# Ones products set between the products of the second z tile, and the first z tile moved ahead

## What was changed

The first z tile moves from behind `project_out(before, 1)` to ahead of `phase1(it, 1)`. The second z tile and eight of the twelve ones products (four for o, four for q) become one function, in which one of o and one of q follow each of the first four z products. The four for k stay at the slot's end.

```diff
-                def kq_sums(it, z_before):
+                def k_sums(it):
...
+                    for i in range(4):
+                        ins = mm(bank[0][:, 4 + i:5 + i], cbuf[:, 0, i // 2, (i % 2) * P:(i % 2 + 1) * P], onesc[:, :],
+                                 start=True, stop=True)
                     ins.then_inc(kq_ss.sem, 1)
...
-                def square_sums(it, z_after):
...
+                def square_sum(it, t):
+                    if not it.live:
+                        return
+                    ins = mm(bank[0][:, 8 + t:9 + t], OS[:, t // 2, (t % 2) * P:(t % 2 + 1) * P], onesc[:, :],
+                             start=True, stop=True)
+                    if t == 3:
+                        ins.then_inc(o_pe.sem, 1)
+
+                def q_sum(it, t):
+                    if not it.live:
+                        return
+                    mm(bank[0][:, t:t + 1], junk[:, t * P:(t + 1) * P], onesc[:, :], start=True, stop=True)
+
+                def z_and_sums(it, before, ahead):
+                    if it.live:
+                        wait(pe, z_ev, it, 1)
+                        if it.at(1).live:
+                            wait(pe, v_cv, it.at(1), 2)
+                        else:
+                            wait(pe, z_ev, it.at(-1), 2)
+                    if before.live:
+                        wait(pe, o_two, before, 2)
+                    if ahead.live:
+                        wait(pe, kq_sq, ahead, 1)
+                        wait(pe, kq_cv, ahead, 2)
+                    steps = [(kc, wh, xh) for kc in range(KC) for wh, xh in ((0, 0), (0, 1), (1, 0))]
+                    for i in range(6):
+                        kc, wh, xh = steps[i]
+                        if it.live:
+                            w = wz[:, wh, :].rearrange("p (a c) -> p a c", a=KC)
+                            ins = mm(bank[1][:, :], w[:, kc, P:2 * P], xnT[:, xh, kc, it.s * 512:(it.s + 1) * 512],
+                                     start=(i == 0), stop=(i == 5))
+                            if i == 5:
+                                ins.then_inc(z_pe.sem, 1)
+                        if i < 4:
+                            square_sum(before, i)
+                            q_sum(ahead, i)
...
                     phase5(it, 0)
+                    z_tile(it, 0)
                     phase1(it, 1)
                     project_out(before, 1)
-                    z_tile(it, 0)
 
                     phase6(it, 0)
                     phase2(it, 1)
                     v_transpose(i1, 1)
-                    z_tile(it, 1)
+                    z_and_sums(it, before, i3)
 
                     phase7(it, 0)
                     phase3(it, 1)
-                    square_sums(before, it)
-                    kq_sums(i3, it)
+                    k_sums(i3)
```

More of the change, by code:

```diff
@@ L686, in _ @@
                 pe.wait_ge(s_pool0, 2)
-                kq_sums(first, Item(-1, 1))
+                pe.wait_ge(kq_sq.sem, 1)
+                pe.wait_ge(kq_cv.sem, 2)
+                for t in range(4):
+                    q_sum(first, t)
+                k_sums(first)
                 pe.wait_ge(s_tg, 1)
```

## The computation

```
q, k, v, z = split(layernorm(x) @ W_qkvz.T)          # q, k, v pass a 4-tap convolution and silu
q, k = q * rsqrt(sum(q*q) + eps), k * rsqrt(sum(k*k) + eps)
for each token t:                                     # state: one 128x128 matrix per value head
    state = state * g_t
    state = state + outer(k_t, b_t * (v_t - k_t @ state))
    o_t = q_t @ state
core = o * rsqrt(mean(o*o) + eps) * (1 + norm_w) * silu(z)
x = x + core @ W_out.T
x = x + experts(layernorm(x))
```

## The kernel as it stood

| | before |
|---|---|
| median of 3 runs | 2374.62 us (2369.07 to 2376.95) |
| the profiled execution | 2379.8 us, its span 2378.1 us |
| PE busy | 2172.9 us (91%) |
| PEld busy (weight loads) | 1578.1 us (66%) |
| DVE busy | 1495.3 us (63%) |
| POOL busy | 1310.8 us (55%) |
| ACT busy | 1248.6 us (53%) |
| mean granted TensorE clock | 0.915 |

### Its profile

One profiled execution on the slowest core, in us unless ns is written; L12 is line 12 of the kernel. 1 busy time (PEld: TensorE's weight loads), 2 busy tenths in 40 slices (PEclk: granted clock), 3 DMA queues, 4 the chain that ended last, 5 costly groups with the idle time before them and its releaser, 6 DMA issues. The chain is left out here.

```text
span 2378.1 us, 42383 instructions
## 1 busy us (share of the span) xinstructions
PE 2172.9 (91%) x13240; PEld 1578.1 (66%) x13240; DVE 1495.3 (63%) x2867; ACT 1248.6 (53%) x2731; POOL 1310.8 (55%) x4301
## 2 busy tenths in 40 slices
PE   4689999999999999999999999999999999985894
PEld 2367767777667767767776776777776676764473
DVE  5566766666677666676676667666667666645211
ACT  3456555555555555555555655565555565532111
POOL 2566566656556655556656655665555665640202
PEclk8799999999999999999999999999999999987997
DMA  2222222222222122222222122222222221113124
GB/s 89 68 59 55 53 52 57 49 61 54 51 59 55 48 54 59 50 59 51 53 52 63 49 55 58 47 56 54 59 50 59 50 57 49 45 21 109 53 86 129
DMA packets 267710, 138.80 MB, mean 58 GB/s; under 512 B 215168, under 2 KB 233568, under 8 KB 267360
## 3 DMA queue, kind: packets, MB, share of 16 engines
q1 hardware_dynamic: 240368, 65.31, 12.4%
q10 hardware_dynamic: 25584, 66.59, 9.9%
q0 software_dynamic: 1536, 4.20, 0.5%
HBM read 110.62 MB, written 25.43 MB: 57 GB/s over the span
## 5 line engine op out<-in xcount | busy, mean ns | idle before, releaser
L1322 POOL TENSOR_TENSOR tmpL<-AL,XL 128x60 f32<-128x60 f32 (+24 forms) x1984 | 561.8, 283 | 613.2 <-DMA AL<-a_blocks 462.7
L1326 POOL TENSOR_TENSOR XL<-XL,tmpL 128x60 f32<-128x60 f32 (+24 forms) x1984 | 581.0, 293 | 155.3
L1066 DVE SCALAR_TENSOR_TENSOR cbuf<-bank,ckq,cbuf 128x510 f32<-128x510 f32 (+2 forms) x384 | 286.7, 747 | 92.7 <-ACT cbuf L808 82.3
L1066 DVE SCALAR_TENSOR_TENSOR cbuf<-bank,cv,cbuf 128x510 f32<-128x510 f32 (+2 forms) x384 | 286.4, 746 | 16.4 <-ACT cbuf L835 5.3
L629 PE MATMUL bank<-wo,zs 128*128 128x256 f32 x1024 | 248.4, 386 | 37.4 <-DVE zs L1131 37.3
L1173 DVE STREAM_TRANSPOSE X<-Y 32x256 f32<-32x256 f32 x192 | 83.3, 434 | 315.1 <-DMA Y<-x_blocks 311.0
L1061 DVE TENSOR_TENSOR AB<-E,bank 128x1024 f32<-128x1024 f32 (+1 forms) x256 | 231.8, 947 | 7.0 <-ACT E L778 5.8
L629 PEld LDWEIGHTS bank<-wo,zs 128*128 128x128 f32 x1024 | 185.7, 191 | 64.5 <-issue 44.1
L852 ACT ACTIVATE zs<-bank 128x512 f32<-128x512 f32 x128 | 76.4, 597 | 244.4 <-PE bank L430 244.4
L808 ACT ACTIVATE cbuf<-bank,ckq 128x512 f32<-128x512 f32 x128 | 88.0, 687 | 214.2 <-PE bank L430 213.3
L430 PE MATMUL bank<-xnT,wz 128*128 128x512 f16 (+1 forms) x816 | 199.4, 381 | 1.0 <-issue 1.0
(11 more groups left out here) (181 smaller groups left out, 4161.3 us busy)
## 6 DMA issues: line engine op xcount, KB each, us to landing
AL<-a_blocks ACTq DMA_DIRECT2D x64, 512.0 KB
GB<-g_rows ACTq DMA_DIRECT2D x63, 512.0 KB, 4.8
a_blocks<-AB SPq DMA_DIRECT2D x256, 32.0 KB, 1.6
x_blocks<-XL SPq DMA_DIRECT2D x64, 128.0 KB, 5.2
Y<-x_blocks SPq DMA_DIRECT2D x256, 32.0 KB, 2.1
AB<-in_W SPq DMA_DIRECT2D x12, 352.0 KB, 3.9
wst<-in_Wkq SPq DMA_DIRECT2D x16, 256.0 KB, 2.8
wst<-in_Wv SPq DMA_DIRECT2D x16, 256.0 KB, 2.5
```

Source lines behind the costliest of these rows:

```text
L1066: ins = v_.scalar_tensor_tensor(out=c, in0=ps[:, :, 0:S - d], scalar=taps[:, 3 - d:4 - d], in1=c, op0=ALU.mult, op1=ALU.add)
L1322: g_.tensor_tensor(t, a_blk[:, j, j + 1:BLK].unsqueeze(1).to_broadcast([P, k, m]), XL[:, r, 0:k, j].unsqueeze(2).to_broadcast([P, k, m]), ...
L1326: ins = g_.tensor_tensor(o, o, t, ALU.subtract)
```

## Forecast, written ahead of the run

TensorE was taken to bound the kernel. Covered waits (about 60 us) plus part of 126 us of clock loss, limited by the ring to 40 to 90 us, were taken as 54 us: 2320 us, range 2278 to 2366.

## Timing with the edit

Change in run time: -3.3%.

The changed kernel takes 2294.57 us (median of 4 runs, 2287.83 to 2302.53), the kernel before beside it 2373.61 us: a ratio of 0.967, 95% interval 0.9634 to 0.9705, or 79 us less.

The account below looks back on a forecast made before the run.

Parts of the forecast that it names:

- main term: TensorE's waits for U32b and zs, covered by the moved first z tile: about 60 us over 64 slots.
- TensorE's two waits: Between 200 and 2000 us, 32.4 us for gated zs and 23.2 us for U32b; both expected to vanish.
- worth about 60 us: Covering both waits with the first z tile, 1.0 us a slot, was to return about 60 us over 64 slots.
- The clock: After the run of twelve the clock falls; a run of four should make falls rarer, returning part of 126 us.
- 126 us: Estimated loss to the lower clock over the 1800 us stretch, about 0.07 x 1800, at mean granted clock 0.93.
- interleaving neither saves nor costs much: Eight ones products placed between z products of the second z tile should change the time little.
- a hidden load paid for by an exposed one: Each ones product loads its own weights; one hidden load is paid for by one z load exposed.
- The ring: Decayed tiles through DMA and GpSimd's inversion to X, 49.3 us; limits the gain to 40 to 90 us.
- 31.5 us a slot: The ring's bound: decayed tiles end 13.7 us into a slot, so two slots need 63.0 us.
- 30.7 us: The ring's bound per slot where the clock doesn't fall, given as about 30.7.
- 0.85 us: Gain per slot taken from the ring's range of 0.6 to 1.4 us: 54 us in all.
- its assumed part: The unspecified part of the 126 us clock loss counted on from shortening the run of twelve to four.

## Review

### Why the prediction was right in its time and wrong in its main term

The main cause of the 79 us is TensorE's clock. Before, the twelve ones products stood in one run of 2.77 us at the end of each slot, and around the end of most of these runs (49 times in 56 slots) the granted clock fell to 1.2 GHz for some microseconds, nearly always without idle time ahead of the fall. In one slot it stood at 0.53 from 1203.90 to 1207.50 us; through the run just ahead, TensorE was busy and at full clock:

```profile
1201.10:1203.90 2.80, 2.80 (x27) 1.00 0.03 6
```

With eight of the twelve taken out of that run, and nothing else changed in TensorE's order, the mean granted clock between 200 and 2000 us rose from 0.93 to 1.00, and the kernel took 2291.69 us, 3.7% less than before, though nothing was interleaved and the first z tile stood at its old place. That is the whole gain, within the intervals. Whether the length of the run counts or its place just ahead of phase 0 is not shown.

- **That TensorE's two waits, for U32b and for the gated z tile (zs), would vanish when the first z tile fills them** was right (55.6 us fell to 0.2 us). **That this is worth about 60 us** is the step that failed. Moving that tile alone brought 1.4% (2350.48 us), and beside the interleaved products it brought nothing: 2287.13 us without it, 2294.57 us with it. The time came back as a wait for X, 67.0 us. With the last 8 of the 31 steps of GpSimd's inversion left out, the move did bring 56 us (2168.63 us with it, 2224.89 us without), so the price was right and the room for it was missing.
- **The clock** was named, but as a part of 126 us that might come back. It was the main term: by the granted clock the loss went from about 2.2 to 0.9 us a slot, and to nearly nothing where the run was cut and the z tile not moved. The 126 us itself was somewhat high, as it counts every product as twice as long at half the clock: with the run cut and nothing else changed, TensorE's busy time fell by 1.8 us a slot, about 100 us over the same 56 slots. The changed kernel doesn't get all of it: waiting for X puts idle time behind the four products that are left, and each of its 24 falls came within or right behind such a wait. With the 8 steps of the inversion left out, its clock from 400 to 1800 us was 1.00.
- **That interleaving neither saves nor costs much** was right for the time (2287.13 us interleaved, 2291.69 us with the eight in one run, the first z tile at its old place in both). Its reason, a hidden load paid for by an exposed one, was off: the stretch took 2.73 us interleaved and 3.00 us in sequence.
- **The ring** from the decayed tiles through DMA and GpSimd's inversion to X was right as the limit, and so was its size: 31.5 us a slot was read from one slot before and 30.7 us estimated for a clock that doesn't fall, without showing from which rows; 30.8 us was measured. After the change the decayed tiles end 12.5 us into a slot (median), not 13.7, and from there to phase 0 two slots later it takes 48.6 us (median): about 61 us for two slots. The ring made the two gains share one room instead of adding up. The sum took 0.85 us of the 0.6 to 1.4 that the ring allows; between 200 and 2000 us 1.37 was measured, near the upper end, because the clock gave more than its assumed part. So 2320 us was forecast and 2294.57 us measured, inside the range. The range held because the ring bounds the gain whichever part fills it; that the time came out inside although the 60 us term gave nothing is in part luck.

On the clock, the Trainium skill's page "TensorE: Matmul & The Clock Gate" (section "HAM oscillation — how this bites in real kernels") has the lower clock come from waits for data in a loop. The changed kernel agrees, as its falls went when the wait for X went. The kernel before differs: its clock stood at 0.93 with only 4.1 us of waits for X, and still at 0.93 with the 8 steps of the inversion left out, while cutting the run of ones products took it to 1.00. Its waits for U32b and zs were not the cause either: they still stood (63.5 us together) where the clock was 1.00. Here the measurement decides: a run of products that each load 128 columns and stream one came ahead of the falls, with no idle time between.

### What to carry to other kernels

Before moving work into a wait, look for the next wait behind it: here a ring through DMA and another engine took back what the covered waits gave, and with that ring shortened the same move was worth 56 us. Look at the granted clock by stretch, not only at busy shares: here a run of twelve products with one streamed column cost more than its own time, and moving eight of them elsewhere in the slot, without any overlap, was worth 3.7%. Two gains that share one limit do not add, so price each alone before adding them.

### What was not expected of the hardware

The ring has a transfer whose time went with the order of two issues. SyncE issues the store of XL to `x_blocks`, waits for it to land, then issues the load of Y; ScalarE issues the 512 KB load of AL at about the same time. In two slots, issues by SyncE and ScalarE, first before:

```profile
1221.76 0.38 SPq L364 DMA_DIRECT2D x_blocks<-XL  x1
1224.04 0.80 SPq L372 DMA_DIRECT2D Y<-x_blocks  x2
```

```profile
1222.26 0.53 ACTq L797 DMA_DIRECT2D AL<-a_blocks  x1
```

and after:

```profile
1233.14 0.38 SPq L364 DMA_DIRECT2D x_blocks<-XL  x1
1241.97 1.93 SPq L372 DMA_DIRECT2D Y<-x_blocks  x4
```

```profile
1232.08 0.53 ACTq L825 DMA_DIRECT2D AL<-a_blocks  x1
```

Where the store is issued ahead of the AL load, Y follows 2.28 us later; where it comes behind, 8.83 us later. Between 900 and 1350 us the store came first in 7 of 13 slots before (2.3 to 3.4 us) and in 3 of 14 after (2.3 to 3.1 us), and in all others it took 5.4 to 10.1 us. From 200 to 2000 us the mean was 5.4 us before and 6.1 after, so the faster slot also lost some 0.7 us in its ring. No run changed this order alone. With the last 8 steps of the inversion left out of the changed kernel, though, the store came first in 55 of 60 slots, with a mean of 3.0 us. So the 126 us by which that kernel was faster are not owed to GpSimd's steps alone. The Trainium skill's page "DMA: Bandwidth & Descriptors" (section "Issuing engines are not separate DMA queues") says that transfers started by different engines share the same DMA engines; the two traces agree, with 8.83 us against 2.28 us for the store.
